# A layer of latent attention and routed low-rank FFN: another order for the latent projections, for the loads of the head weights, and for the last pass

## What was changed

- First stage: the two weights come as one tensor of 24 blocks of 128 columns (4 of kv latent, 8 of k_rope, 12 of q). A block is the stationary operand, 512 tokens move, and the result has features on partitions, so the latents need no transposes. Pass one makes kv latent and k_rope for four groups of 512 tokens, and keeps the transposed h of all of them; pass two makes q's latent, block by block. Results go through five PSUM banks. The layernorm uses BN statistics. Transposes use two banks and ScalarE evicts them.
- The sum of squares over features is a matmul with ones; the root of kv is applied at once; q's reciprocal root, (token) along the free axis, is multiplied in where each head's qn and qr leave PSUM.
- GpSimd loads the weights of head h+2 when head h's projections are through; 14 of 16 blocks of o_w early, the other two in head 14; U, Wr and V in one DMA each.
- Last pass: V's product two steps behind o_w's instead of three, its four parts placed between parts of o_w's; the first four chunks' transposed loads start in the last head; six x buffers instead of five.

```diff
+        def pe_tr(e, c):
+            e.wait_ge(S["h_rdy"], c + 1)
+            for half in range(2):
+                if c >= 1:
+                    e.wait_ge(S["t_ev"], 2 * (c - 1) + half + 1)
+                for k in range(8):
+                    m = e.transpose(PBH(6 + half, 128 * k, 128),
+                                    B(HB(c) + 1024 * half + 128 * k, 128), B(O_ID, 128))
+                m.then_inc(S["t_pe"], 1)
+
+        def pe_first(e, n, g, w):
+            if n >= NBA:
+                e.wait_ge(S["a_ev"], n - NBA + 1)
+            if g == 0:
+                e.wait_ge(S[f"w_in{w_slot(w)}"], 16 * w_round(w))
+            if w == 0:
+                e.wait_ge(S["t_ev"], 8 * (g + 1))
+            s = O_W + 2048 * w_slot(w)
+            for k in range(16):
+                m = e.matmul(PB(n % NBA), B(s + 128 * k, 128), B(HT(g, k), 512),
+                             start=(k == 0), stop=(k == 15), skip_group_check=True)
+            m.then_inc(S["a_pe"], 1)
...
 def tensor_program(e):
...
-            for c in range(NTC):
-                n = 7 * c
-                e.wait_ge(S["ln_out"], c + 1)
...
+            for c in range(4):
+                pe_tr(e, c)
+            for g in range(4):
+                for b in range(12):
+                    pe_first(e, 12 * g + b, g, b)
+                    if b == 5:
+                        e.wait_ge(S["ks_rdy"], g + 1)
...
+                        e.matmul(PB(5), B(O_ONES, 128), B(P1_ACCB, 512), start=True, stop=True,
+                                 skip_group_check=True).then_inc(S["ks_pe"], 1)
+                    if g in (1, 2) and b in (5, 7, 9, 11):
+                        pe_tr(e, 4 * g + 4 + (b - 5) // 2)
+                if g == 0:
+                    for c in range(4, 8):
+                        pe_tr(e, c)
+            for b in range(12):
                 for g in range(4):
+                    pe_first(e, 48 + 4 * b + g, g, 12 + b)
+
             for num, (kind, whose, part, size, _) in enumerate(GROUPS[0]):
                 pe_proj(e, num, kind, whose, part, 0, size, size)
+                if num == 4:
+                    for g in range(4):
+                        e.wait_ge(S["acc"], 41 + g)
+                        e.matmul(PB(2 + g), B(O_ONES, 128), B(P2_ACCB + 512 * g, 512), start=True,
+                                 stop=True, skip_group_check=True).then_inc(S["qs_pe"], 1)
...
 def vector_program(e):
...
+            dve_ln4(e, 0)
...
+                if g == 0:
+                    dve_ln4(e, 4)
...
+            for m in range(48):
+                b, g = divmod(m, 4)
+                e.wait_ge(S["a_pe"], 48 + m + 1)
...
+                e.tensor_scalar_mul(QLAT(g, b), PB((48 + m) % NBA), F(F_QLN + b, 1)).then_inc(
+                    S["q_ev"], 1)
+                if m >= 1:
+                    dve_q_sum(e, m - 1)
...
+        def dve_ln4(e, c):
+            dve_stats(e, c)
+            dve_stats(e, c + 1)
+            dve_norm(e, c)
+            dve_stats(e, c + 2)
+            dve_norm(e, c + 1)
+            dve_stats(e, c + 3)
+            dve_norm(e, c + 2)
+            dve_norm(e, c + 3)
...
 def dve_proj(e, num, kind, whose, part):
...
-            e.tensor_copy(dst, PB(bank)).then_inc(S["pj_ev"], 1)
+                if num < G_BASE[1]:
+                    e.wait_ge(S["rq_rdy"], part + 1)
+                dst = B((A_QN if kind == "qn" else A_QR)[b] + 512 * part, 512)
+                e.tensor_tensor(dst, PB(bank), RSTQ(part), ALU.mult).then_inc(S["pj_ev"], 1)
...
 def gpsimd_program(e):
...
+            e.wait_ge(S["x_in1"], 16)
+            for w in range(14):
+                pool_load_wab(e, w)
             pool_load_head(e, 0)
+            for w in range(14, 24):
+                e.wait_ge(S["a_pe"], w_freed(w))
+                pool_load_wab(e, w)
...
             for h in range(NH):
-                if 1 <= h < NH - 1:
-                    e.wait_ge(S["pj_pe"], G_BASE[h + 1])
-                    pool_load_head(e, h + 1)
...
+                e.wait_ge(S["pj_pe"], G_BASE[h + 1])
+                if h + 2 < NH:
+                    pool_load_head(e, h + 2)
...
                 if h == NH - 1:
...
+                    e.dma_start(B(P_UA, 8192), ua).then_inc(S["wu"], 16)
+                    e.dma_start(B(P_WR, 512), wrt).then_inc(S["wrt"], 16)
+                    e.dma_start(B(P_VA, 8192), va).then_inc(S["wv"], 16)
...
 def pe_out_step(e, i):
...
+            if i < NTC:
...
+                pe_o(e, i, 0, 0, 16)
+            if i >= 2:
+                c = i - 2
+                e.wait_ge(S["z_rdy"], c + 1)
...
+            if i < NTC:
+                pe_o(e, i, 1, 0, 8)
+            if i >= 2:
...
+                e.wait_ge(S["zt_ev"], i - 1)
+                pe_v(e, i - 2, 0)
```

More of the change, by code:

```diff
@@ L28 @@
 O_ID = 0
[L29 to L52, removed]
+O_KEEP = 128
+O_ONES = 256
+O_OH = 384
+O_ATTRB = 448
+O_WAB = 480
+O_RSTQ = 640
+O_AW0 = 4736
+O_KR0 = 8832
+O_KVLAT = 10880
+O_QLAT = 19072
+O_HT = 43648
@@ L53 @@
+O_W = 76416
+NB = 105088
+P1_X = O_QLAT
+P1_H = O_QLAT + 16384
+P1_KRS = O_QLAT + 20480
+P1_ACC = O_QLAT + 22528
+P1_SQ = O_QLAT + 23552
+P1_KVF = O_RSTQ
+P1_RK = O_KR0
+P1_ACCB = O_KR0 + 1024
+P2_ACC = O_W + 2048 * 10
+P2_ACCB = O_W + 2048 * 8
+P2_SQ = O_W + 2048 * 9
+A_KN = (43648, 53888)
+A_QN = (45696, 55936)
+A_QR = (47744, 57984)
+A_KR = (O_KR0, 60032)
+A_W = (O_AW0, 49792)
+A_V = 62080
+A_SQ = 66304
+A_P = 70400
+A_AT = 73472
+A_OW = 75008
 NP = 6
 NAT = 3
-P_UA = 41984
-P_VA = 50176
-P_WR = 88576
@@ L91 @@
[L91 to L94, removed]
+P_UA = O_QLAT
+P_VA = O_QLAT + 8192
+P_WR = O_QLAT + 16384
+P_H2 = 40064
+P_Z = 42112
+P_ZT = 70400
+P_H2T = 66304
+P_AT = (43648, 45696, 47744, 49792)
+P_XR = (O_RSTQ, O_KVLAT, O_KVLAT + 4096, 35968, 53888, 62080)
+F_QLN = 0
+F_KVLN = 12
@@ new lines @@
+F_EPS = 16
+F_ST = 20
+F_ESB = 64
+F_BN = 96
+F_RT = 144
+F_AWB = 240
+F_MX = 272
+F_T4 = 274
+F_M2 = 282
+F_PR = 284
+F_LR = 285
+F_RT2 = 286
+F_NB = 288
+F_RZ = 292
+NF = 304
+NX = 6
+NA = 4
+NW = 14
+NK = 4
+NBA = 5
+(S_MEAN, S_VAR, S_VARR, S_T0, S_RSTD, S_MEAN1, S_VAR1, S_VARR1, S_T01, S_RSTD1, S_NEGM1, S_ZR,
+ S_S2G, S_DEN, S_REC, S_GA, S_F0, S_F1, S_F2) = range(19)
+SEMS = ("const", "small", "awb_pe", "aw_act", "x_in0", "x_in1", "x_in2", "x_in3",
+        "w_in0", "w_in1", "w_in2", "w_in3", "w_in4", "w_in5", "w_in6", "w_in7", "w_in8", "w_in9",
+        "w_in10", "w_in11", "w_in12", "w_in13", "ln_var", "ln_log", "ln_rstd", "h_rdy", "t_pe",
+        "t_ev", "a_pe", "a_ev", "ks_rdy", "ks_pe", "rk_log", "rk_rdy", "kvl_ev", "kr_st0", "kr_st1",
+        "kr_st2", "kr_st3", "q_ev", "acc", "qs_pe", "rq_log", "rq_rdy", "wow", "wu", "wv", "wrt",
@@ new lines, in pe_out_step @@
+                pe_o(e, i, 0, 0, 16)
+            if i >= 2:
+                c = i - 2
+                e.wait_ge(S["z_rdy"], c + 1)
+                if c >= 1:
+                    e.wait_ge(S["zt_ev"], c)
+                for k in range(4):
+                    m = e.transpose(PBH(7, 512 + 128 * k, 128),
+                                    B(P_Z + 512 * (c % 2) + 128 * k, 128), B(O_ID, 128))
+                m.then_inc(S["zt_pe"], 1)
+            if i < NTC:
+                pe_o(e, i, 1, 0, 8)
@@ L489, in pe_out_step @@
+            if i >= 2:
+                if i == 2:
+                    e.wait_ge(S["wv"], 16)
+                e.wait_ge(S["zt_ev"], i - 1)
+                pe_v(e, i - 2, 0)
+            if 1 <= i <= NTC:
+                c = i - 1
+                if i == 1:
+                    e.wait_ge(S["at_ev"], 4 * NH)
+                e.wait_ge(S["h2_rdy"], c + 1)
+                for half in range(2):
                     if c >= 1:
                         e.wait_ge(S["t2_ev"], 2 * c)
-                    if c >= 2:
-                        e.wait_ge(S["zt_ev"], c - 1)
@@ new lines, in pe_out_step @@
+                    m.then_inc(S["t2_pe"], 1)
+            if i < NTC:
+                pe_o(e, i, 1, 8, 16)
+            if i >= 2:
+                pe_v(e, i - 2, 1)
+            if i < NTC:
+                if i == 0:
+                    e.wait_ge(S["at_ev"], 4 * NH - 1)
+                pe_o(e, i, 2, 0, 16)
+            if i >= 2:
+                pe_v(e, i - 2, 2)
+            if 1 <= i <= NTC:
+                c = i - 1
+                if i == 1:
+                    e.wait_ge(S["wu"], 16)
+                    e.wait_ge(S["wrt"], 16)
+                e.wait_ge(S["t2_ev"], 2 * (c + 1))
+                if c >= 1:
+                    e.wait_ge(S["z_rdy"], c)
+                    e.wait_ge(S["zt_ev"], c)
+                h2t = P_H2T + 2048 * (c % 2)
+                for k in range(16):
+                    e.matmul(PB(6), B(h2t + 128 * k, 128), B(P_UA + 512 * k, 512),
+                             start=(k == 0), stop=(k == 15), skip_group_check=True)
+                    m = e.matmul(PB(7, 0, NE), B(h2t + 128 * k, 128), B(P_WR + 32 * k, 32),
+                                 start=(k == 0), stop=(k == 15), skip_group_check=True)
```

(173 more changed lines are left out.)

586 lines of the change are left out of this document (227 added, 359 removed).

## What the kernel has to compute

```python
# x: one sequence, 2048 tokens x 2048; 16 heads, 128 + 64 (rope part) for q and k, 128 for v
h  = layernorm(x)
q  = (rmsnorm(h @ q_a_w) * q_a_ln_w) @ q_b_w             # latent of 1536 -> 16 x 192
kv_raw = h @ kv_a_w                                      # 512 latent + 16 x 64 k_rope
kv = (rmsnorm(kv_raw[:, :512]) * kv_a_ln_w) @ kv_b_w     # -> 16 x (128 k_nope + 128 v)
k  = concat(k_nope, k_rope)
p  = softmax(causal(q @ k.T / sqrt(192)))                # per head
x  = x + concat_heads(p @ v) @ o_w
h2 = layernorm(x)
sc = h2 @ Wr.T                                           # 32 experts, top 2
g  = softmax(sc) * top2_mask(sc);  g = g / (g.sum() + 1e-8)
y  = einsum('ts,tsr,srd->td', g, h2 @ U, V)              # rank 16 for each expert
x  = x + y * (0.9 + 0.2 * (g @ sigmoid(attr @ Wa)))
```

## The kernel as it stood

| what | value |
|---|---|
| median of 3 runs | 2204.09 us (2202.07 to 2285.92) |
| the profiled execution | 2202.52 us, span of its slowest core 2201.0 us |
| TensorE matmul / weight load | 1642.1 us (75%) / 849.1 us (39%) |
| VectorE / ScalarE / GpSimd | 880.0 us (40%) / 477.3 us (22%) / 177.4 us (8%) |
| mean granted TensorE clock, slowest core | 0.874 |
| DMA | 116.45 MB, mean 53 GB/s |
| TensorE's longest wait, L385 for VectorE's L621 | 172.9 us in 32 pieces |

### Its profile

The page is one execution under the profiler, slowest core; times in us unless marked ns, Lnnn a source line. Parts: engine busy times, 40 slices in busy tenths (PEclk is TensorE's granted clock), DMA queues, the critical chain, the costliest instruction groups (busy, mean ns, idle before and its releaser), DMA issues.

```text
span 2201.0 us, 30042 instructions; the slowest of 8 cores (2184.6 to 2201.0 us)
## 1 busy us (share of the span) xinstructions
PE 1642.1 (75%) x10433; PEld 849.1 (39%) x10433; DVE 880.0 (40%) x1672; ACT 477.3 (22%) x883; POOL 177.4 (8%) x386
## 2 busy tenths in 40 slices
PE   0666666635676671888888888888888579999996
PEld 0222223212232230455555555555555334444442
DVE  2566666631223322433333333333333214554553
ACT  0000000000000000144444444444444331111110
POOL 1000000010000001011111111111111400000000
PEclk9766767767888886899999999999999889999996
DMA  9011111043000009011111111111111572332311
GB/s 173 20 39 39 39 39 47 30 67 53 15 10 15 15 10 162 14 27 35 28 35 27 35 27 35 27 35 27 35 27 30 81 155 60 125 115 96 123 69 77
DMA packets 110574, 116.45 MB, mean 53 GB/s; under 512 B 89440, under 2 KB 91488, under 8 KB 104288
## 3 DMA queue, kind: packets, MB, share of 16 engines
q1 hardware_dynamic: 92480, 75.58, 11.7%
q0 software_dynamic: 17952, 38.95, 10.9%
HBM read 115.70 MB, written 29.36 MB: 66 GB/s over the span
## 4 chain that ended last, share of the span: by engine, by line
PE 64%; DVE 15%; DMA 9%; issue 5%; DVEq 3%; ACT 2%; POOL 2%; ACTq 0%; POOLq 0%; SPq 0%
PE PS L393 19%; PE PS L547 11%; PE PS L471 6%; PE PS L591 5%; PE PS L569 5%; PE PS L571 5%; PE PS L536 3%; DMA AB<-kvb 3%; PE PS L513 3%; DVE AB L632 3%; PE PS L482 2%; DMA kr_spill<-AB 2%; DMA AB<-qa 2%; PE PS L385 2%; DVE AB L615 2%
## 5 line engine op out<-in xcount | busy, mean ns | idle before, releaser
L393 PE MATMUL PS<-AB 128*128 128x512 bf16 x1536 | 412.5, 438 | 125.0 <-DVE AF L660 46.6
L860 ACT ACTIVATE AB<-PS,AF 128x512 bf16<-128x512 f32 (+3 forms) x640 | 396.1, 625 | 412.4 <-PE PS L571 392.7
L766 DVE CAST AB<-PS 128x512 bf16<-128x512 f32 x224 | 154.5, 690 | 410.5 <-PE PS L547 241.1
L547 PE MATMUL PS<-AB 128*128 128x512 bf16 x1152 | 313.8, 381 | 0.2 <-issue 0.2
L393 PEld LDWEIGHTS PS<-AB 128*128 128x128 bf16 x1536 | 166.1, 110 | 363.1 <-issue 232.9
L385 PE MATMUL PS<-AB 128*128 128x128 bf16 x640 | 77.0, 280 | 239.3 <-DVE AB L621 172.9
L591 PE MATMUL PS<-AB 128*128 128x129 bf16 x2176 | 233.8, 223 | 20.7 <-POOL AB L369 20.7
L569 PE MATMUL PS<-AB 128*128 128x512 bf16 (+3 forms) x640 | 225.6, 352 | 25.9 <-ACT AB L860 25.0
L471 PE MATMUL PS<-AB 128*128 128x512 bf16 x1024 | 232.0, 381 | 11.1 <-DMA AB<-attn_spill 11.1
L591 PEld LDWEIGHTS PS<-AB 128*128 128x128 bf16 x2176 | 170.7, 99 | 155.7 <-issue 49.9
L571 PE MATMUL PS<-AB 128*128 128x512 bf16 (+3 forms) x640 | 225.4, 352 | 0.0
(11 more groups left out here) (98 smaller groups left out, 1228.1 us busy)
## 6 DMA issues: line engine op xcount, KB each, us to landing
AF<-x SPq DMA_DIRECT2D x23, 1024.0 KB, 5.5
AB<-x SPq DMA_DIRECT2D x9, 1024.0 KB, 4.9
out<-AB SPq DMA_DIRECT2D x9, 1024.0 KB, 4.5
AB<-ow POOLq DMA_DIRECT2D x16, 512.0 KB, 27.4
attn_spill<-AB SPq DMA_DIRECT2D x64, 128.0 KB, 2.0
out<-AF SPq DMA_DIRECT2D x7, 1024.0 KB, 4.6
AB<-qa POOLq DMA_DIRECT2D x16, 384.0 KB, 27.4
AB<-kva POOLq DMA_DIRECT2D x16, 384.0 KB, 20.9
```

The source lines that it names most:

```text
L393: m = e.matmul(PB(b), B(O_LN1 + 2048 * k + 128 * c, 128), B(O_WBIG + 1536 * k + 512 * b, 512), start=(k == 0), stop=(k == 15), skip_group_ ...
L547: m = e.matmul(PB(bank), B(w + 128 * k, 128), B(O_QLAT + 2048 * k + 512 * part, 512), start=(k == 0), stop=(k == size - 1), skip_group_che ...
L766: e.tensor_copy(dst, PB(bank)).then_inc(S["pj_ev"], 1)
L860: e.activation(B(A_P + 512 * (st % NP) + o, w), PB(st % 2, o, w), ACT.Exp, bias=F(F_NB + h % 2, 1), scale=SCALE).then_inc(S["exp_act"], 1)
```

## On the chip

The kernel now needs 26.8% less time.

The kernel after takes 1611.96 us (median of 8 runs, 1611.02 to 1614.27) against 2203.85 us before: a ratio of 0.7315, 95% interval 0.7305 to 0.7325, 592 us less. The prediction said 1648 us. In some executions the cores of one die are granted a lower clock and the time is longer (1651.94 us once for the kernel after, 1784.93 us for the one-bank kernel of experiment 3, 1751.69 us for the kernel of experiment 6); the ratios leave these out.

The account below looks back on a forecast made before the run. TensorE was taken as what the change acts on. From 2204 us, 438 (first stage), 11 (head 0's projections), 58 (heads), 29 (behind the last head) and 20 (last pass) were subtracted, giving 1648 us, range 1590 to 1720.

Parts of the forecast that it names:

- The first stage: Latent projections: 1536 matmuls at the last pass's rate, 349 us, plus start, norms, transposes and lower clock: 425 us, 438 less.
- The clock: First stage: matmuls at the last pass's 0.227 us each, with 12 us for the lower clock while first weights arrive.
- Heads: Heads' stretch: weights two heads ahead remove 53.2 us of kvb waits and a little at a head's start, 58 us.
- Way to the last pass: Behind the last head: the 20.7 us behind GpSimd's masks and part of the 11.1 us for attn_spill go, 29 us.
- Last pass: Last pass, nearly all TensorE: one drain step less and fewer waits give 20 us.
- The start of the first stage: Beginning of the first stage: 30 us for inputs and four norms, added to the matmul time.

Follow-up runs that it names:

- experiment 3: The kernel after, with one PSUM bank instead of five for the 96 results of the first stage: 1746.67 us, a single profiled execution.
- experiment 6: The kernel after, with transposed loads ahead of x and the loads of U, Wr and V after the last head's tenth step: 1605.7 us, ratio 0.7285.

## Afterwards

### Why the prediction was right, and which of its terms were off

The forecast was 1648 us, with a range of 1590 to 1720, and 1612 us lies within it. The main cause of the gain is that TensorE hardly waits in the first stage any more: it was idle for 376 of 863 us there, and is now idle for 51 of 409 us, and its busy time there fell from 487 to 358 us. Together that is 454 of the 592 us. That step was forecast within 16 us. Three smaller terms were off, two too small and one too large, and the misses partly cancel.

**The first stage (438 us predicted, 454 us measured) is the main cause.** The step was that the 1536 matmuls would run at the rate of the last pass, 349 us; they took 337.5 us, with 6.3 us of waits inside. The sum had 375 us of work (matmuls, 14 us of transposes, 12 us for the lower clock at the start) and 50 us of idle time; measured were 358 and 51 us. The transposes took 21.9 us and not 14, and ahead of the second token group TensorE was idle for 10.3 us, with 6.7 us of transposes between, where the sum had 20 us. No wait for the new weight blocks is in the trace, as was said. What allows all this is the new form (features on partitions, 512 tokens a block, latents not transposed back, VectorE at 159 instead of 360 us), and runs bound its parts. The old form with its q loop reordered, the norm of one chunk overlapped by the matmuls of the next, took 2131.5 us, and with VectorE's layernorm shortened and its transpose evictions moved to ScalarE as well 2089.4 us: 113 us off the first stage. These two edits left the second of the old form's two loops alone, where TensorE still waited for 159 us, so 113 us need not be the most that the old form could give. The new form with a single PSUM bank, so that every block waits for an eviction, still began head 0's projections at 545 us, 318 us before the old one. The five banks are worth the other 136 us. Between weight layout, missing transposes, less VectorE work and loads that overlap work, the 318 us were not split further; weight waits alone were 29 us for qa and 34 us for kva before.

**The clock was half foreseen.** TensorE's busy time in the first stage fell by 129 us. Of these, 77.0 - 21.9 = 55 us are transposes (640 before, 256 now), and 412.5 - 337.5 = 75 us are 1536 matmuls of the same size at a higher granted clock, 0.97 for 0.76; that was in the sum, through the rate of the last pass. It was forgotten in the heads.

**Heads (58 us predicted, 76 us measured).** The step said that the 53.2 us of waits for kvb, a head's weights, go, and a little besides. They went. What was left out is that the matmuls between the waits become faster: the granted clock rose from 0.97 to 1.00 and the busy time fell from 721 to 695 us for the same work. With only the loads put back to one head ahead, the kernel took 1659.4 us: 36 us of waits returned, the clock fell to 0.97 again and 14 us of busy time came on top. So the earlier loads are worth 47 of the 76 us; the other 29 us came with the rest of the change, and which part of it gave them stays open.

**Way to the last pass (29 us predicted, 14.5 us measured).** This step failed. I took GpSimd's 20.7 us away, rightly (1.3 us are left), and also counted on a part of the 11.1 us for the transposed loads; that wait grew to 16.2 us. In the new order the loads of U, Wr and V, 8 MB read, and 4 MB of x are issued from 1189.8 to 1195.0 us, just ahead of the last head's first store. This store, 128 KB, which the transposed loads need, then takes 36.7 us to land. With the transposed loads ahead of x the wait for them fell to 5.8 us, with 2.3 us for VectorE new, and the ratio from 0.7315 to 0.7259. With U and V issued later too the store landed in 1.7 us, but TensorE then waited 9.5 us for x by way of VectorE, and the ratio was 0.7285, not distinguishable from 0.7259. The DMA share of the stretch is 0.88. The first reordering took off half of TensorE's wait (16.2 to 8.1 us), the second nothing more. So what is left there looks like volume, not order; that no order is better was not shown.

The Trainium skill, in "DMA: Bandwidth & Descriptors", section "Queues, rings and completion order", has each DMA engine take turns between the queue rows that have work, a packet at a time. The traces agree as far as they go: the store was held up both by x in its own queue (36.7 to 25.9 us when x went behind it) and by U and V in GpSimd's queue (about 25 to 1.7 us when they went later). From 1180 to 1245 us GpSimd's queue moved 4.33 MB in 432 packets, 10 KB each, while 7819 of the stretch's 8719 packets hold under 512 bytes. If small packets take turns with such large ones, that would explain how 8 MB in the other queue can hold up 128 KB; this is an argument from the sizes, and no run changed them.

**Last pass (20 us predicted, 34 us measured).** Right in kind. TensorE's idle time in the pass fell from 36 to 10.5 us: before, 30.4 us went to V's product waiting for VectorE to empty its bank, now all its waits in the pass come to 6.7 us. The wait for the transposed loads lies ahead of the cut in both kernels. The busy time fell from 370 to 362 us, at a clock of 0.98 for 0.95. The waits of before and of after for V's product:

```profile
PE PS L482 <- DVE AB L706: 21.3, 14, 6.2
PE PS L482 <- DVE AF L706: 9.1, 9, 1.1
```

```profile
PE PS L616 <- ACT AB L1086: 3.3, 1, 3.3
PE PS L616 <- DVE AB L836: 1.0, 1, 1.0
```

The step behind the last chunk that was left out, and the spread parts of V, were not tried one by one.

**The start of the first stage (30 us predicted, 32.8 us measured)** was right by luck. The step counted inputs and four norms, and the norms were not the last thing: TensorE's transposes wait for four small constants, and kvln, 2 KB, landed 27.5 us after its issue, behind 4 MB of x in its queue and beside the weights. TensorE waited 22.2 us for it, while the first normalised chunk was ready at about 16 us.

### What to carry to other kernels

When an engine is idle between short bursts, count what the form forces on the other engines for each unit of output (a norm, a transpose there, a transpose back, their evictions) before adding overlap: here overlap and a lighter VectorE in one of the old form's two loops gave 113 us, and the form without the chain, with banks enough to evict behind, gave 454. When waits are taken from the profile's rows, price the matmuls beside them at the rate of a dense stretch too. And when many loads are brought forward into one short stretch, look for the small transfer that gates the next stage and put it ahead (here that halved a wait of 16.2 us). The constant of 2 KB that landed after 27.5 us behind 4 MB of x suggests the same for constants; no run moved it.

### What the runs showed of the hardware that was not expected

Nearly the same busy share goes with two clocks. In the new form with one PSUM bank, TensorE was busy 133 of 200 us, in pieces of 3.6 us with 1.75 us between them, and its granted clock was 1.00, the 2.4 GHz level throughout. In the q loop of the kernel before it was busy 126 of 200 us at 0.70, a mixture of 1.2 and 2.4 GHz; there a chunk has a wait of 5.9 us and then some 8 us of short transposes with waits between them:

```profile
199.75 2.75 PE L393 MATMUL PS<-AB 128*128 128x512 bf16 x12
208.44 1.01 PE L385 MATMUL PS<-AB 128*128 128x128 bf16 x8 [5.93 <-DVE AB L621]
210.41 0.58 PE L385 MATMUL PS<-AB 128*128 128x128 bf16 x4 [0.95 <-DVE AB L632]
212.47 1.01 PE L385 MATMUL PS<-AB 128*128 128x128 bf16 x8 [1.48 <-DVE AB L632]
214.00 1.18 PE L385 MATMUL PS<-AB 128*128 128x128 bf16 x8 [0.52 <-DVE AB L626]
216.23 11.84 PE L393 MATMUL PS<-AB 128*128 128x512 bf16 x48 [1.05 <-DVE AB L626]
```

So the share of busy time alone does not tell the clock. The two loops differ in the length of their waits and in the short transposes, and which of the two brings the clock down was not separated. That the one-bank kernel would fall to 0.76 was one of my theories for it, and it did not.

All eight cores can run dense matmuls at the full clock: between 200 and 400 us of the kernel after each core was busy 198 to 200 us, at a granted clock of 1.00, and 337.5 us for 1536 matmuls of 512 columns is 2.33 columns a nanosecond. The Trainium skill, in "TensorE: Matmul & The Clock Gate", says in its Part 1, on the clock gate, that a die goes to 1.95 GHz, 13/16 of its clock, once a third core of it starts dense matmuls, on the default power profile. That profiled execution differs from it, and the measurement decides; no row tells which power profile the chip had. But one kept trace has such a clock. In the profiled execution of the kernel after with x behind the transposed loads and U and V later, core 1 was granted 0.81 from 112 to 208 us, and core 0 of the same die too, while cores 2 and 3 of that die ran the same matmuls at 1.00. The same 96 matmuls, on core 1 and on core 3:

```profile
109.17 25.37 PE L518 MATMUL PS<-AB 128*128 128x512 bf16 x96 [1.42 <-ACT AB L984]
```

```profile
103.67 20.88 PE L518 MATMUL PS<-AB 128*128 128x512 bf16 x96 [1.56 <-ACT AB L984]
```

From 224 us on core 1 was at 1.00 again, in matmuls as dense. So 0.81 of the full clock does occur here under dense matmuls on all cores, on two cores of a die and for some 100 us; what sets it off is not shown.
